# A decoder block on one core: values reordered, mask by transfers, and powered attention, recurrence and ternary FFN joined into one stage

## What was changed

In the first attention the loads of the inputs and of the value weights are cut into four pieces each; the values of three row blocks are computed part by part, and those of the fourth block after the second projection of the first head. ScalarE rounds the value weights of the next group of heads at the end of the one before. In the blockwise FFN the selecting matmuls go: the transposed mask is stored to memory once per token group and read back in four quarters, each spread over the 128 partitions by a transfer that ScalarE issues. The powered stage and the ternary FFN become one function without a barrier between them. Its ternary buffers lie over buffers that the attention no longer needs; the weights come through two buffers instead of four. The recurrence of the last group, its layer norms and the rest of the preparation are spread by fixed numbers over the 64 hidden blocks. In that last recurrence VectorE's reciprocal takes the place of two ScalarE activations and two products. The last rows are normalised half by VectorE and half by ScalarE and stored in four pieces.

```diff
 # first attention
+            for kt in range(KT):
+                sp.dma_start(xT_raw[:, kt], xT_dram[0, :, kt]).then_inc(xT_piece[kt], 16)
+                wv_pieces(0, kt)
...
-                    for i in range(TB):
-
-                        for kt in range(KT):
-                            if i == 0:
-                                pe.wait_ge(xT_split, s * KT + kt + 1)
-                                pe.wait_ge(w_split, g * 4 * KT + kt + 1)
...
+                    for kt in range(KT):
+                        for i in range(TB - 1):
+                            values(i, kt)
...
                         if j:
                             weighted(j - 1)
+                        else:
+                            for kt in range(KT):
+                                values(TB - 1, kt)
                         scores(j)
 # blockwise FFN
+            def store_mask(t):
+                act.wait_ge(maskT_ready, t + 1)
+                act.dma_start(mask_dram, maskT[:]).then_inc(mask_stored, 16)
+
+            def load_mask(t, quarter):
+                if quarter == 0:
+                    act.wait_ge(mask_stored, t * 16 + 16)
+                rows = mask_dram[quarter * QUARTER:(quarter + 1) * QUARTER].unsqueeze(0).broadcast_to([P, QUARTER, TOK])
+                act.dma_start(mask_rows[:, quarter % 2], rows).then_inc(mask_loaded, 16)
...
-                    dve.tensor_tensor(act_m[:, i % 2], act_f[:, i % 2], bank[6][:], ALU.mult).then_inc(masked_ready, 1)
+                    dve.tensor_tensor(act_m[:, i % 2], act_f[:, i % 2], mask_rows[:, i // QUARTER % 2, i % QUARTER], ALU.mult).then_inc(masked_ready, 1)
...
-                    if not first or i:
-                        pe.wait_ge(masked_ready, t * NB + i)
-                    pe.sem_inc(pe_waited, 1)
-                    nc.tensor.matmul(bank[6][:], pick[:, i], maskT[:, par], start=True, stop=True).then_inc(b_done, 1)
 # powered attention, recurrence and ternary FFN, VectorE
             def quotient(r, c):
 
                 n = r * KT + c + 1
+                if r == TG - 1:
+
+                    dve.wait_ge(S["den_ready"], n)
+                    dve.reciprocal(den_inv[:, c % 2], den[:, c]).then_inc(S["den_inv_ready"], 1)
+                    dve.wait_ge(S["num_ready"], n)
+                    dve.wait_ge(S["den_inv_ready"], n)
+                    dve.scalar_tensor_tensor(zT[:, c], zT[:, c], -1.0, den_inv[:, c % 2], ALU.mult, ALU.mult).then_inc(S["z_ready"], 1)
+                    return
...
+                    if not more:
+                        if m == 0:
+                            in_statistics(0)
+                        if m == 1:
+                            normalise(0)
+                        if m == 2:
+                            scales(0)
+                            quantise(0)
+                            clip(0)
...
+            for n in range(TG * NB):
+                scaled_gate(n)
+                if n:
+                    product(n - 1)
+                if n == 0:
+                    residual(TG - 1)
+                if n == 1:
+                    x3_statistics(TG - 1)
+                if n == 2:
+                    x3_rows(TG - 1)
...
+                if n in (11, 13, 23, 28):
+                    scans(3, (11, 13, 23, 28).index(n))
+                if n in (12, 14, 27, 29):
+                    fraction(3, (12, 14, 27, 29).index(n))
+                if n in (17, 21, 31, 32):
+                    quotient(3, (17, 21, 31, 32).index(n))
...
 # the same, TensorE
-            rows_back(TG - 1)
...
+            for n in range(TG * NB):
+                if n:
+                    hidden(n)
+                use = slots.get(n, ())
+                if use:
+                    turn(*use[0])
+                if n >= 2:
+                    back(n - 2)
+                if len(use) > 1:
+                    turn(*use[1])
+            back(TG * NB - 2)
+            back(TG * NB - 1)
 # decoder
-    powered_attention_and_wkv(nc, x2_dram, ctxT_dram, w_powered_dram, gamma_dram, beta_dram, wu_dram, w_row_dram, x4_dram)
-    ternary_ffn(nc, w_ternary_dram, x4_dram, out_dram)
+    powered_wkv_ternary(nc, x2_dram, ctxT_dram, w_powered_dram, gamma_dram, beta_dram, wu_dram, w_row_dram, w_ternary_dram, x4_dram, out_dram)
```

More of the change, by code:

```diff
@@ L200, in _ @@
                     o_evac(HG - 1)
+                if more:
+                    act.wait_ge(v_done, g * 16 + 17)
+                    wv_high(g + 1)
+            with act.Fori(0, GROUPS - 1) as g:
+                body(g, True)
+            body(GROUPS - 1, False)
         @block.vector
@@ L925, in body @@
                     act.activation(act_h[:, i % 2], act_m[:, i % 2], ACT.Copy).then_inc(act_high, 1)
+                    if i % QUARTER == 0 and i + QUARTER < NB:
+                        load_mask(t, i // QUARTER + 1)
+                    if more and i == STORE_AT:
+                        store_mask(t + 1)
+                    if more and i == STORE_AT + 1:
+                        load_mask(t + 1, 0)
                     if first:
@@ L981, in mask_columns @@
                 dve.wait_ge(maskT_done, t + 1)
-                par = parity(t)
-                dve.tensor_copy(maskT[:, par], smallb[0:NB, 0:TOK]).then_inc(maskT_ready, 1)
+                if not (isinstance(t, int) and t == 0):
+                    dve.wait_ge(mask_stored, t * 16)
+                dve.tensor_copy(maskT[:], smallb[0:NB, 0:TOK]).then_inc(maskT_ready, 1)
             dve.wait_ge(ident_ready, 2)
@@ L1195, in powered_attention_and_wkv @@
         uses = [("xt", 0, kt) for kt in range(KT)] + [("v", 0, i) for i in range(TB)] + [("q", 0, 0), ("k", 0, 0)]
-        for t in range(TG + 1):
-            attend, recur, more = t < TG, t > 0, t + 1 < TG
+        for t in range(TG):
             for m in range(KT):
[L1199 to L1203, removed]
+                uses += [("su", t, m)] + ([("q", t, m + 1)] if m < 3 else [])
+                if t >= 2 and m == 0:
+                    uses += [("zn", t - 2, i) for i in range(TB)]
+                if t:
@@ L1216, in claim, with ps_u @@
+        def ps_u(n):
+            return (ring[1], ps_num)[n % 2]
         def claim(pe, *use):
[L1217 to L1220, removed]
+            if use in tail_place:
+                n = tail_place[use]
+                last = tail[n - 1] if n else None
+            else:
+                n = place[use]
+                last = uses[n - 2] if n >= 2 else None
+            if last:
+                read, per = emptied[last[0]]
+                pe.wait_ge(read, last[1] * per + last[2] + 1)
+            elif use in tail_place:
+                pe.wait_ge(S["excess_ready"], TG * KT)
@@ L1335, in _, with low @@
                     if t >= 2 and m == 1:
-                        x4_rows(t - 2)
-                if t < TG:
+                        ln4.power_step(gps, t - 2)
+                        for i in range(TB):
+                            x4_row(t - 2, i)
+                    if t == TG - 1 and m == 0:
+                        ln_in.power_step(gps, 0)
+                if t < TG - 1:
                     ln3.power_step(gps, t)
                     lower_keys(t)
-            x4_rows(TG - 1)
+            def low(n):
+                gps.wait_ge(F["prod_high"], n + 1)
+                gps.tensor_tensor(prod_l[:, n % 4], prod[:, n % 2], prod_h[:, n % 4].bitcast(F32), ALU.subtract).then_inc(F["prod_split"], 1)
+            for n in range(TG * NB):
+                if n:
+                    low(n - 1)
+                if n == 2:
+                    ln3.power_step(gps, TG - 1)
+                if n == 3:
+                    lower_keys(TG - 1)
+                if n == 6:
+                    ln4.power_step(gps, 2)
+                if 6 <= n < 10:
+                    x4_row(2, n - 6)
+                if n == 7:
+                    ln_in.power_step(gps, 1)
+                if n in (11, 13):
+                    entry_values(3, (n - 11) // 2)
+                if n in (17, 18):
+                    entry_values(3, n - 15)
+                if n in (20, 36, 52):
+                    ln_out.power_step(gps, (n - 20) // 16)
+                if n == 21:
+                    ln_in.power_step(gps, 2)
+                if n == 37:
+                    ln4.power_step(gps, 3)
+                if n == 39:
+                    ln_in.power_step(gps, 3)
+            low(TG * NB - 1)
+            ln_out.power_step(gps, TG - 1)
         @block.scalar
@@ L1436, in _ @@
+            for t in range(TG):
+                recur, more = t > 0, t + 1 < TG
+                for m in range(KT):
+                    score_squares(t, m)
+                    if m < 3:
+                        columns("q", t, m + 1)
+                    if m:
+                        oT_highs(t, m - 1)
                     if recur:
@@ L1438, in _ @@
                             entries(t - 1, c)
-                    if attend and m < 3:
+                    if m < 3:
```

(203 more changed lines are left out.)

647 lines of the change are left out of this document (267 added, 380 removed).

## The computation

```python
x = _layernorm(x + _L0_attn_ref(x, ...))      # softmax attention, 16 heads of 128
x = _layernorm(x + _L0_xattn_ref(x, ctx, ...))  # linear cross attention
x = _layernorm(x + _L0_ffn_ref(x, ...))       # blockwise FFN, 4 of 16 blocks kept per row
x = _layernorm(x + _L1_attn_ref(x, ...))      # "powered": causal, squared scores
x = _layernorm(x + _L1_xattn_ref(16, 128, 512, w, u, x, ctx))  # wkv recurrence over 128 steps
x = _layernorm(x + _L1_ffn_ref(x, ...))       # ternary FFN

# _L0_attn_ref
qkv = (x @ w_qkv.T).reshape(B, S, 3 * H, D)
weights = jax.nn.softmax(jnp.einsum('bqhd,bkhd->bhqk', q, k) * scale)
return jnp.einsum('bhqk,bkhd->bqhd', weights, v).reshape(B, S, H * D) @ w_out.T

# _L0_ffn_ref
_, idx = jax.lax.top_k(prob, TOP_K)
mask = mask.at[jnp.arange(n)[:, None], idx].set(1.0)
h = jax.nn.gelu(jnp.einsum('nf,ibf->nib', xf, W1b), approximate=False) * mask[:, :, None]
y = jnp.einsum('nib,fib->nf', h, W2b)

# _L1_xattn_ref, one step of the recurrence
y = (A * p + E * vt) / (A * q + E)

# _L1_ffn_ref: x is normalised and quantised to 8 bits per row, the weights are signs
g = jax.nn.silu(ternary_matmul(xq, W_g))
u = ternary_matmul(xq, W_u)
return ternary_matmul(g * u, W_d)
```

## Where the time went without the edit

| what | value |
|---|---|
| median of 3 runs | 2392.74 us |
| the profiled execution's own time | 2392.94 us |
| its span in the profile | 2391.2 us |
| TensorE busy | 2105.7 us (88%) |
| VectorE busy | 1099.8 us (46%) |
| ScalarE busy | 809.4 us (34%) |
| GpSimd busy | 479.2 us (20%) |

### One profiled run, no edit

The page is one execution under the profiler, slowest core; times in us unless marked ns, Lnnn a source line. Parts: engine busy times, 40 slices in busy tenths (PEclk is TensorE's granted clock), DMA queues, the critical chain, the costliest instruction groups (busy, mean ns, idle before and its releaser), DMA issues. The chain is left out here.

```text
span 2391.2 us, 29901 instructions
## 1 busy us (share of the span) xinstructions
PE 2105.7 (88%) x11242; PEld 1650.7 (69%) x11264; DVE 1099.8 (46%) x1871; ACT 809.4 (34%) x1656; POOL 479.2 (20%) x381
## 2 busy tenths in 40 slices
PE   8999999999999986999959999995897888149997
PEld 6888888888888875778837777774675666125554
DVE  2332223333333325777654312222658768736664
ACT  4324333433343324222224222221534434145342
POOL 3001100300030002121012222222122624523333
PEclk9999999999999997999979999997899998569998
DMA  4011002000200003000032100001201101061101
GB/s 176 26 54 60 18 18 88 18 18 18 88 18 20 33 2 121 36 1 35 18 106 88 71 18 35 0 36 76 106 1 36 38 34 54 18 246 53 53 35 53
DMA packets 22142, 120.93 MB, mean 51 GB/s; under 512 B 3120, under 2 KB 3120, under 8 KB 9392
## 3 DMA queue, kind: packets, MB, share of 16 engines
q1 hardware_dynamic: 22064, 119.88, 13.3%
HBM read 103.09 MB, written 16.78 MB: 50 GB/s over the span
## 5 line engine op out<-in xcount | busy, mean ns | idle before, releaser
L217 DVE COPY a_kT<-a_ring 128x512 f32<-128x512 f32 x64 | 44.3, 692 | 374.1 <-PE a_ring L62 374.1
L60 PE MATMUL a_ring<-a_xT_h,a_w_h 128*128 128x512 f32 x512 | 208.0, 406 | 0.0
L147 POOL TENSOR_TENSOR a_w_l<-a_w_raw,a_w_h 128x512 fp32r<-128x512 f32 x64 | 80.1, 1308 | 606.9 <-ACT a_w_h L160 606.9
L62 PE MATMUL a_ring<-a_xT_h,a_w_l 128*128 128x512 f32 x512 | 200.4, 391 | 0.0
L61 PE MATMUL a_ring<-a_xT_l,a_w_h 128*128 128x512 f32 x512 | 199.9, 390 | 0.0
L1026 DVE TENSOR_TENSOR c_act_m<-c_act_f,c_bank 128x512 f32<-128x512 f32 x64 | 44.0, 688 | 247.5 <-ACT c_act_f L923 247.0
L878 POOL TENSOR_TENSOR c_act_l<-c_act_m,c_act_h 128x512 fp32r<-128x512 f32 x64 | 83.0, 1296 | 312.3 <-ACT c_act_h L925 312.3
L171 ACT ACTIVATE a_probs<-a_ps_s,a_negmax 128x128 f32<-128x128 f32 x256 | 90.7, 367 | 155.8 <-DVE a_negmax L224 155.8
L1853 POOL TENSOR_TENSOR f_prod_l<-f_prod,f_prod_h 128x512 fp32r<-128x512 f32 x64 | 83.0, 1297 | 170.1 <-ACT f_prod_h L1891 170.1
L923 ACT ACTIVATE c_act_f<-c_bank 128x512 f32<-128x512 f32 x64 | 38.2, 597 | 226.3 <-PE c_bank L62 226.3
L2068 PE MATMUL f_ps_y<-f_down,f_prod_h 128*128 128x512 f32 x256 | 109.4, 427 | 5.5 <-POOL f_prod_l L1853 5.5
(11 more groups left out here) (334 smaller groups left out, 5230.4 us busy)
## 6 DMA issues: line engine op xcount, KB each, us to landing
a_xT_raw<-in_xT_dram SPq DMA_DIRECT2D x17, 1024.0 KB, 4.9
a_w_raw<-in_w_attn_dram SPq DMA_DIRECT2D x16, 1024.0 KB, 9.5
f_w_raw<-in_w_ternary_dram SPq DMA_DIRECT2D x12, 1024.0 KB, 8.4
c_res<-in_w_ffn_dram SPq DMA_DIRECT2D x32, 256.0 KB, 3.2
acc<-in_x_dram SPq DMA_DIRECT2D x1, 4096.0 KB, 21.9
b_c_raw<-in_ctxT_dram SPq DMA_DIRECT2D x4, 1024.0 KB, 6.6
x_dram<-acc SPq DMA_DIRECT2D x4, 1024.0 KB, 4.1
c_xs<-x_dram SPq DMA_DIRECT2D x4, 1024.0 KB, 5.7
```

Of the source, the lines that this page charges most:

```text
L60: nc.tensor.matmul(out, st_h, mv_h, start=first, stop=False)
L62: return nc.tensor.matmul(out, st_l, mv_h, start=False, stop=last)
L147: gps.tensor_tensor(w_l[:, c, kt], w_raw[:, c, kt * D:(kt + 1) * D], w_h[:, c, kt].bitcast(F32), ALU.subtract).then_inc(w_split, 1)
L217: dve.tensor_copy(kT[:, j % 2], ring[2 * (j % 2) + 1][:]).then_inc(k_ready, 1)
```

## Forecast, written ahead of the run

It took TensorE to bound the first attention and blockwise FFN, and VectorE to pace most of the first 43 joined blocks. Join 64 us (93 - 19 - 14 + 4), mask 8 and values 17 sum to about 90 us: 2301 us, between 2274 and 2325.

## Measured

Faster: a run takes 2.9% less time than it did.

The changed kernel takes 2323.57 us (median of 4 runs, 2321.42 to 2327.02) against 2393.39 us for the kernel before beside it: a ratio of 0.9711, 95% interval 0.9694 to 0.9728, or 70 us less. That is inside the forecast range, at its slow end, and the parts are not the ones that were forecast.

What follows compares the result with a forecast made beforehand.

Steps and rivals of the forecast that it cites:

- hole of 93 us: Between the powered attention's last output projection and the ternary FFN, TensorE idles; the joined loop fills this, gaining 93 us.
- the mask by transfers: Blockwise FFN: 64 selecting products go, about 0.22 us of TensorE's time each, 14 us less some 6 us: 8 us gained.
- the reordered values: First attention: late values fill 14.0 us of waits and piecewise loads start TensorE about 4 us sooner: 17 us gained.
- The joined loop: 64 ternary FFN blocks: VectorE needs 4 to 5.5 us in most of the first 43, pacing them; 268 us, 19 more.
- The reciprocals: Joined loop: four VectorE reciprocals of 3353 ns each, counted among the pieces moved between the ternary blocks.
- The price ahead of the last output projection: Powered attention: preparing the first ternary rows puts about 14 us on VectorE before its last output projection.
- The end: End of the kernel: a shorter end gives back 4 us.
- the trip of the first mask through memory: Blockwise FFN: the first mask travels to memory and back, costing some 6 us of the 14 us gained.
- The 14.0 us of waits ahead of the scores: First attention: the late quarter of the values fills 14.0 us of waits before the scores.
- The head start: First attention: piecewise loads start TensorE about 4 us sooner.
- The strongest way to the other side: Joined loop: VectorE's pieces add to TensorE's time in 43 blocks, 6.7 us each; kernel ends at 2400 us; slower: chance 0.02.

## Looking back

### Why the prediction was right, and which of its terms were not

The time fell by 70 us, from 2393.39 to 2323.57 us. The main cause is that the join of the last two stages filled a hole of 93 us in which TensorE had nothing to do: with the join alone undone the kernel took 2359.77 us, 36.2 us more. The rest came from the mask by transfers and the reordered values: both of them without the join made the kernel 33.4 us faster than before. The forecast was 90 us, made of 64, 8 and 17 us. The direction and the places were right; three sizes were not, and their errors partly cancelled. That the time came inside the range, 1.4 us from its end of 2325 us, is luck: by the forecast's own sum, with the 36 us that the join was worth in place of 64 us, the kernel would have ended at about 2329 us, and what brought it back is that the mask by transfers gave 14 us more than was forecast for it.

**The joined loop: forecast 268 us for the 64 ternary blocks, measured 293.5 us.** This is the step that failed. The forecast added up VectorE's durations per block and let VectorE pace the first 43 blocks. It put VectorE's need at 4 to 5.5 us in most of them and put nothing for VectorE's waits. VectorE is in fact only 65% busy in this stretch; in the first 44 blocks its work comes to 3.7 us a block, and a block takes 4.9 us; nearly all of the rest is waiting. Its instructions stand in one order, and in six of these blocks the next of them needs a small power that GpSimd has in its program behind the low part of a product that VectorE has only just made: after that product, ScalarE's copy (0.63 us), GpSimd's subtraction (1.26 us) and the power (1.01 us) add to 3.0 us of waiting each time, once 5.2 us, 20.3 us in all. While VectorE stands, it does not free the one bank into which TensorE writes a block's gate products. With the nine power steps moved ahead of the subtractions, and nothing else changed, the kernel took 2308.61 us, 15.0 us less, the stretch 278.3 us, and TensorE's wait for the gate bank fell from 13.1 to 1.8 us. Of the 10 us that still lie between this and 268 us, 4 us are the change of ScalarE's table in two blocks, 1.28 us each way: with the exponentials there left out as well, the stretch took 274.3 us and the kernel 3.7 us less, a difference that by itself lies within the two intervals. The other 6 us were not taken apart. The Trainium skill, "TensorE: Matmul & The Clock Gate", section "Architectural detail: the array is 16× 32×32, not 1× 128×128", says that ScalarE's and VectorE's queues are strictly first in, first out; the trace agrees, with VectorE idle 3.00 us while a later gate product, whose bank TensorE had filled, waits in line. The Trainium skill, "ScalarE activation tables: per-element evaluation and per-set limits", section "What a function is on this engine", gives 1283 ns between functions of different sets; the trace agrees with 1.28 us.

**The reciprocals: right in duration, smaller in effect.** The forecast counted four reciprocals of VectorE's in the joined loop at 3353 ns each, read from another stage; they took 3345 ns. With copies of 0.42 us in their place the kernel took 7.0 us less, not the 11.7 us by which VectorE's work fell: two of the four blocks stopped at 3.61 us, the length of the loop's last blocks, in which TensorE is busy 14.93 of 15 us, and VectorE's waits for the gate bank and for the powers grew by 3.6 us.

**The price ahead of the last output projection: right in size.** The forecast was 14 us for preparing the first ternary rows on VectorE there; the powered attention grew by 15.0 us between the two profiles, and by 10.6 us against the run in which only the join was undone. The new waits of TensorE there stand behind VectorE: 4.4 us for the clipped first rows of the ternary input, and 12.3 us for the norms of the attention, where the run without the join has 2.4 us.

**The end: forecast 4 us shorter, measured 3.1 us longer.** The last stores do land sooner after their issue (2.3 us waited for, against 3.9 us). But behind them stands the block in which GpSimd clears the semaphores of the stage, and the joined stage has those of both: counted in the code, 103 instead of 39. The waits of the queue engine in the last microseconds, kernel before:

```profile
SPq L1778 <- DMA out_dram<-f_res: 3.9, 1, 3.9
SPq L42 <- PEq L42: 2.9, 1, 2.9
```

and after:

```profile
SPq L42 <- PEq L42: 7.8, 1, 7.8
SPq L1205 <- DMA out_dram<-d_res: 2.3, 1, 2.3
```

The lines of L42, the clearing block, grew by 4.9 us. No run changed the number of semaphores alone, but the same wait at the ends of the other stages goes with it: in the kernel before it is 2.7, 2.9, 3.5, 4.6 and 4.8 us with 31, 39, 43, 58 and 65 semaphores, and in the kernel after 3.3, 3.6, 4.6 and 7.8 us with 39, 44, 58 and 103. All these waits together went only from 18.6 to 19.3 us: the joined stage clears once, at its end, what the two stages before cleared at two ends.

**The mask by transfers: forecast 8 us, measured 22 us.** The forecast gave each of the 64 selecting products 0.22 us of TensorE's time, from the rate of the stream around it. Each cost about 0.5 us: the starts before, at and after it lie 0.32, 0.32 and 0.34 us apart where the stream has 0.23 us, and one such product per block put back without a reader or a wait cost 31.7 us, 0.50 us each (28.9 us, 0.45 us each, by the stretch of the blockwise FFN alone). The other term, the trip of the first mask through memory, was forecast at 6 us and shows as one wait of 8.2 us.

**The reordered values: forecast 17 us, measured 11 us.** The forecast took TensorE for busy all the time in the first attention; it was so for 865.9 of 890.9 us. The 14.0 us of waits ahead of the scores went as forecast. The head start, forecast at 4 us, was 2.3 us and did not hold: the first matmul started at 8.0 us instead of 10.3 us, but at the first query projection TensorE waited 4.4 us for ScalarE, which evacuates the values only after it has rounded all query, key and output weights, until 21.7 us. In the first 40 us TensorE was busy for 27.64 us (28.80 us before), at a granted clock that averaged 0.91 of full speed over its two levels (1.00 before). At the start of each of the three later groups of heads it waited 1.0 us for the low part of the weights, which it had not done before. Over the whole first attention its idle time fell from 25.0 to 16.0 us and its busy time by 2.3 us. This was read from the traces and not tried by a run.

The strongest way to the other side, in which VectorE's pieces would add to TensorE's time in 43 blocks at 6.7 us each, did not happen: the first 44 blocks took 4.9 us each on average, and only five of them over 7.3 us.

### What to carry to other kernels

When work is spread over the blocks of a loop, follow each in-order engine through one block and ask what the small helper on another engine stands behind: here a power of four numbers cost 3 us each time because it was written after a step that depended on the waiting engine's own last product, and moving it ahead gave 15 us. Price a matmul that goes by the starts of its neighbours in the trace, before and after it, not by the rate of the stream; here that was the difference between 14 and 32 us. Filling a hole of 93 us gave 36 us: the work in the hole has to be paid for again wherever it lands, and an engine at two thirds of its time is not free for it when it must also wait.

### What the runs showed that was not expected

A bf16 product of 16 rows between float32 products costs TensorE about 0.5 us for a 128x512 result (0.45 to 0.50 us in the run with 64 of them put back), more than twice the 0.23 us by which the float32 products follow one another, although its own weight load shows only 90 ns and the float32 loads 188 ns. The clearing of the semaphores at the end of the program went from 2.9 us with 39 of them to 7.8 us with 103 when two stages became one.
